# Full-attention stage: row maxima and exponentials over 1024 score columns at a time

### What does this kernel compute?

```
q = rmsnorm_per_head(xn @ Wq) * q_gamma        # 16 heads, 2048 x 64
k, v = split(xn @ Wkv)                         # k normed in the same way
s = q @ k.T                                    # 2048 x 2048 a head
p = exp(s - rowmax(s))
x = x + concat_heads(p @ v / rowsum(p)) @ Wo
```

### What does the change do?

The maxima and the exponentials are taken over two banks (a side, 1024 columns) in one instruction in place of one bank in each. One exponential now raises `exp_sb` by 2 and one maximum waits for both banks of its side. On ACT the order after the first exponentials becomes: high part of bank 2 of the tile before, the stored result, high part of bank 3 of the tile before, and then the exponential of side 1; before, the exponential of bank 2 stood ahead of the high part of bank 3. On DVE the order becomes: maximum of side 0, low parts 2 and 3 of the tile before, maximum of side 1. PE's instructions and their order stay as they were.

```diff
@@ -1357,9 +1357,9 @@
         v2 = sb("v2", [P, NT, 2, 2, DH], F32R)
         p_hi = [sb(f"p_hi{i}", [P, NT, QG, P], F32R) for i in range(2)]
         p_lo = [sb(f"p_lo{i}", [P, NT, QG, P], F32R) for i in range(2)]
-        mx = sb("mx", [P, 2, NKB])
+        mx = sb("mx", [P, 2, 2])
         nm = sb("nm", [P, 2])
-        rs = sb("rs", [P, 4, QG, NKB])
+        rs = sb("rs", [P, 4, QG, 2])
         ri = sb("ri", [P, 2, 2, QG])
         cT = sb("cT", [P, 2, QG * P])
         y = sb("y", [P, NT, P])
@@ -1652,12 +1652,13 @@
             tiles = projected(i) if h2 else ()
             g = result_group(i)
 
-            def exponentials(b):
+            def exponentials(side):
                 neg_max.wait(act, unit(head, i) + 1)
                 pT_ps.wait(act, unit(head, i - 1) * NKB)
-                act.activation(pr[i % 2][:, 512 * b:512 * b + 512], ps[:, b, :], ACT.Exp,
+                act.activation(pr[i % 2][:, 1024 * side:1024 * side + 1024],
+                               ps[:, 2 * side:2 * side + 2, :].rearrange("p b n -> p (b n)"), ACT.Exp,
                                bias=nm[:, i % 2:i % 2 + 1],
-                               accum_out=rs[:, i // QG % 4, i % QG, b:b + 1]).then_inc(exp_sb.sem, 1)
+                               accum_out=rs[:, i // QG % 4, i % QG, side:side + 1]).then_inc(exp_sb.sem, 2)
 
             def high_before(b):
                 if i:
@@ -1675,15 +1676,13 @@
                 store_result(act, head, NGR - 1)
                 continue
             exponentials(0)
-            exponentials(1)
             high_before(2)
             if g is not None:
                 store_result(act, head, g)
-            exponentials(2)
             high_before(3)
+            exponentials(1)
             if tiles:
                 copy_tile(act, pair + 1, tiles[0], 1)
-            exponentials(3)
             if i == 0 and h2 == 0:
 
                 pv_kt.wait(act, head * NGR * NKB)
@@ -1719,8 +1718,8 @@
         for u in range(2):
             for b in range(NKB):
                 low_of(v, 0, u, b)
-        for b in range(NKB):
-            maximum(v, 0, 0, b)
+        for side in range(2):
+            maximum(v, 0, 0, side)
         with v.Fori(0, HP // 2) as hq:
             for e in range(2):
                 for h2 in range(2):
@@ -1760,11 +1759,12 @@
         v.tensor_tensor(p_lo[g % 2][where], ps[:, PT_BANK + b % 2, :].rearrange("p (a c) -> p a c", c=P),
                         p_hi[g % 2][where].bitcast(F32), ALU.subtract).then_inc(p_lo_sb.sem, 1)
 
-    def maximum(v, head, i, b):
-        s_ps.wait(v, unit(head, i) * NKB + b + 1)
-        v.tensor_reduce(mx[:, i % 2, b:b + 1], ps[:, b, :], axis=AX.X, op=ALU.max).then_inc(bank_max.sem, 1)
-        if b == NKB - 1:
-            bank_max.wait(v, unit(head, i) * NKB + NKB)
+    def maximum(v, head, i, side):
+        s_ps.wait(v, unit(head, i) * NKB + 2 * side + 2)
+        v.tensor_reduce(mx[:, i % 2, side:side + 1], ps[:, 2 * side:2 * side + 2, :].rearrange("p b n -> p (b n)"),
+                        axis=AX.X, op=ALU.max).then_inc(bank_max.sem, 1)
+        if side:
+            bank_max.wait(v, unit(head, i) * 2 + 2)
             exp_sb.wait(v, unit(head, i - 1) * NKB)
             v.tensor_reduce(nm[:, i % 2:i % 2 + 1], mx[:, i % 2, :], axis=AX.X, op=ALU.max,
                             negate=True).then_inc(neg_max.sem, 1)
@@ -1796,11 +1796,13 @@
                 low_of(v, head + 1, 1, 2)
                 low_of(v, head + 1, 1, 3)
                 continue
-            for b in range(NKB):
-                if i + 1 < NT:
-                    maximum(v, head, i + 1, b)
-                if i and b in (1, 2):
-                    low_parts(v, head, i - 1, b + 1)
+            if i + 1 < NT:
+                maximum(v, head, i + 1, 0)
+            if i:
+                low_parts(v, head, i - 1, 2)
+                low_parts(v, head, i - 1, 3)
+            if i + 1 < NT:
+                maximum(v, head, i + 1, 1)
             low_parts(v, head, i, 0)
             low_parts(v, head, i, 1)
             if i == NT - 1:
@@ -1812,8 +1814,8 @@
                 sum_squares(v, pair + 1, (i - 4) // 2)
             if h2 and i == 10:
                 mean_squares(v, pair + 1)
-        for b in range(NKB):
-            maximum(v, head + 1, 0, b)
+        for side in range(2):
+            maximum(v, head + 1, 0, side)
         add_result(v, head, NGR - 2)
         add_result(v, head, NGR - 1)
```

### What does the profiler show before the change?

One profiled execution on the slowest core, in us unless ns is written; L12 is line 12 of the kernel. 1 busy time (PEld: TensorE's weight loads), 2 busy tenths in 40 slices (PEclk: granted clock), 3 DMA queues, 4 the chain that ended last, 5 costly groups with the idle time before them and its releaser, 6 DMA issues. The chain is left out here.

```text
span 6521.8 us, 142043 instructions
## 1 busy us (share of the span) xinstructions
PE 5578.1 (86%) x49788; PEld 3877.4 (59%) x49788; DVE 5012.8 (77%) x6239; ACT 3769.5 (58%) x6856; POOL 3423.8 (52%) x2170
## 2 busy tenths in 40 slices
PE   3688888888888868998998999986888888888888
PEld 1455555555555546777777777764555555555555
DVE  4677777777777776887887888886778877778777
ACT  2455545554455536777777777763555555555554
POOL 1667667766666752210210211125777777777777
PEclk7899999999999989999999999998999999999999
DMA  1122121212212120000000000001221222121212
GB/s 37 46 51 65 45 60 50 65 50 56 51 49 67 49 52 2 2 3 2 3 3 1 3 3 1 1 18 55 51 68 45 67 51 65 48 68 49 64 51 61
DMA packets 184952, 257.28 MB, mean 39 GB/s; under 512 B 54984, under 2 KB 79940, under 8 KB 182468
## 3 DMA queue, kind: packets, MB, share of 16 engines
q1 hardware_dynamic: 184516, 251.14, 14.9%
HBM read 44.44 MB, written 1.05 MB: 7 GB/s over the span
## 5 line engine op out<-in xcount | busy, mean ns | idle before, releaser
L1116 DVE TENSOR_TENSOR f_prod<-ps,f_tab 128x2048 f32<-128x2048 f32 x394 | 901.4, 2288 | 459.7 <-ACT f_sq L948 448.5
L758 PE MATMUL ps<-f_wqkv,f_xs 128*128 128x512 f32 x2360 | 1186.8, 627 | 61.5 <-issue 38.1
L1284 POOL TENSOR_TENSOR f_stat<-f_stat,minus_half 128x16 f32<-128x16 f32 x394 | 1154.2, 2929 | 32.8
L1275 POOL TENSOR_TENSOR f_qk<-f_prod 128x512 f32<-128x512 f32 x394 | 504.0, 1279 | 764.5 <-DVE f_prod L1116 592.2
L1128 DVE TENSOR_TENSOR f_qk<-f_qk,f_stat 128x1024 f32<-128x1024 f32 x392 | 706.9, 1813 | 190.0 <-POOL f_stat L1284 188.5
L1765 DVE TENSOR_REDUCE b_mx<-ps 128x1 f32<-128x512 f32 x1028 | 685.6, 688 | 200.0 <-PE ps L1494 193.8
L1641 ACT ACTIVATE b_p_hi<-ps 128x512 fp32r<-128x512 f32 x1024 | 614.3, 600 | 285.0 <-PE ps L1502 273.1
L1760 DVE TENSOR_TENSOR b_p_lo<-ps,b_p_hi 128x512 fp32r<-128x512 f32 x1024 | 684.7, 683 | 53.1 <-ACT b_p_hi L1641 50.5
L1844 POOL TENSOR_TENSOR b_both<-b_qkv 128x1024 f32<-128x1024 f32 x36 | 68.2, 1894 | 1243.5 <-ACT b_qkv L1626 1243.5
L1502 PE MATMUL ps<-ident,b_pr 128*128 128x128 f32 x4096 | 639.0, 279 | 86.2 <-DVE b_p_lo L1760 64.8
L948 ACT ACTIVATE f_sq<-ps 128x1024 f32<-128x1024 f32 x394 | 404.0, 1025 | 521.8 <-PE ps L758 521.8
(11 more groups left out here) (195 smaller groups left out, 11252.0 us busy)
## 6 DMA issues: line engine op xcount, KB each, us to landing
f_vbd<-f_vtok SPq DMA_DIRECT2D x1176, 128.0 KB, 2.3
f_vbd<-f_vtok SPq DMA_DIRECT2D x784, 64.0 KB, 2.0
f_wqkv<-in_Wqkv SPq DMA_DIRECT2D x14, 1536.0 KB, 8.1
f_wo<-in_Wo SPq DMA_DIRECT2D x12, 512.0 KB, 4.0
f_tabs<-in_tabs SPq DMA_DIRECT2D x2, 2048.0 KB
f_w<-in_W SPq DMA_DIRECT2D x12, 341.0 KB, 3.0
f_w<-in_W SPq DMA_DIRECT2D x24, 64.0 KB
b_w<-in_b_Wkv SPq DMA_DIRECT2D x18, 64.0 KB, 2.0
```

What stands on the lines that cost most here:

```text
L758: last = pe.matmul(dst[:, 512 * half:512 * half + 512], xs[:, j * P:(j + 1) * P], w, start=True, stop=True)
L1116: v.tensor_tensor(prod[u][:], src.unsqueeze(2).broadcast_to([P, H, 2, DH]), tab[j % 2][:, u].unsqueeze(1).broadcast_to([P, H, 2, DH]), ALU ...
L1284: pool.tensor_tensor(st, st, minus_half[:, 0:H], ALU.pow).then_inc(rinv.sem, 1)
```

### How fast was the old version?

| what | value |
|---|---|
| median of 3 runs | 6517.33 us (6517.31 to 6531.7) |
| profiled execution, span | 6521.8 us |
| stretch 2480 to 4380 us (the full attention) | 1900.00 us |
| PE busy in it | 1771.58 us |
| DVE busy in it | 1567.51 us |
| ACT busy in it | 1466.11 us |
| granted TensorE clock in it | 0.99 |
| exponential, 512 columns (L1658) | 1024 times, mean 689 ns |
| read of its accumulator (L1658) | 1024 times, mean 209 ns, starts before the exponential's span ends |

### What was predicted before the run?

PE was taken as close to the bound before, and a ring through ACT, PE and DVE of about 8.1 us as longer than PE's plain-tile work after. Losses of 300 + 32, about 330 us, gave 6850 us, range 6710 to 6970.

### What happened to the run time?

The kernel now needs 5.7% more time.

| | before | after |
|---|---|---|
| median of 4 runs | 6524.51 us | 6902.75 us |
| ratio, 95% interval | | 1.0573 [1.055, 1.0597] |
| profiled execution, span | 6521.8 us | 6910.3 us |
| the full attention, its own stretch | 1904 us | 2286 us |
| PE busy in that stretch | 1774.92 us | 1837.17 us |

The stretch runs from the first transpose of queries and keys to the last output projection of the stage. It is 382 us longer, and the profiled spans differ by 388.5 us, so the loss lies in this stage. DVE and ACT did less work in it, 33 and 82 us less, and the kernel is slower all the same.

A forecast was written before the change was run, and what follows sets the result against it.

The forecast's parts named there:

- The cheaper instructions save nothing directly: Full attention, ACT and DVE: a wide exponential about 1.2 us, a wide maximum about 1.2 for 1.38; idle engines, nothing saved directly.
- Score 2 moves by 1.7 us: Query tile: score 2 waits for transpose 3, high part 3 and the wide exponential until 3013.85, not 3012.13; 1.7 us later.
- The ring is about 8.1 us, and plain tiles lose about 1.7 us: Plain tiles: ring through ACT, PE and DVE about 8.1 us, longer than PE's work; each loses about 1.7 us.
- The prediction's own chain of times: Query tile: transpose done 3012.1, high part 3012.7, exponential and read 3013.85, next row maximum about 3017.0 in place of 3014.90.
- The 64 tiles with projections already take 8.1 us of PE work and lose perhaps 0.5 us: Tiles with projections: about 8.1 us of PE work already, so perhaps 0.5 us lost each, 32 us together.
- 176 plain tiles lose 1.7 us each, 300 us: Full attention: some 176 of 256 tiles are plain inner ones and lose about 1.7 us each, 300 us together.
- The other side: Ring has unseen slack, PE stays the bound, cheaper maxima save 0.3 us a tile: 6440 us; faster by over 0.3%: 0.05.

### Why was the prediction right?

**The main cause.** The full attention went from a stage in which PE had little slack to one closed ring of waits: 8.02 us from row maximum to row maximum in the usual tile, in place of 6.3 to 6.7. On that ring ScalarE must copy the high part of bank 3, which waits for a transpose that itself waits for the first half's scores, before it may take the second half's exponential, and only then can scores 2 and 3 be made. PE stands idle for 1.31 us at that place in a usual tile. With that one line of ScalarE's order put back and everything else left as changed, the ratio fell from 1.0573 to 1.0267: more than half of the loss. Width costs as well: a score waits for an exponential of 1024 columns and the row maximum for a maximum of 1024 columns behind the last score. With both orders held as in the change, going from narrow to wide exponentials took the ratio from 1.0177 to 1.0419, and wide maxima took it on to 1.0573. The shares of order and width depend on which is changed first: in ScalarE's old order wide exponentials took the ratio from 1.0141 to 1.0267 only.

**"The cheaper instructions save nothing directly", right.** ACT's busy time in the stage fell by 82 us and DVE's by 33 us, and none of it reached the end. With only the maxima made wide and put in VectorE's new order, the kernel took 1.0141 times as long.

**"Score 2 moves by 1.7 us", right in kind, a little large.** The prediction followed the exponential behind transpose 3 and high part 3, as it ran. Measured from the row maximum, score 2 starts at 5.00 us for 3.51 before: 1.5 us.

**"The ring is about 8.1 us, and plain tiles lose about 1.7 us", right in its path, in part by luck in its number.** The ring is 8.02 us in most tiles. The prediction's own chain of times gave more: the next row maximum at 3017.0 us after one at 3008.62 is 8.4 us, and it wrote 8.1 without a step between. Score 2 stood 0.2 us too late in that chain, and the way from score 2 to the row maximum was put at 3.15 us for 3.03 measured. The wide exponential was put at 1.2 us with its read and shows 1113 ns, the read starting before its end and finishing 0.1 us after it; the wide maximum was put at 1.2 us and takes 1224 ns.

**"The 64 tiles with projections already take 8.1 us of PE work and lose perhaps 0.5 us", wrong, and the loss too small.** The trace before had the intervals themselves: eight such intervals in a row took 56.3 us, 7.04 us each, so 8.1 us of work does not fit into one. After, they take 8.14 us on average, a loss of 1.1 us, and 70 us for the 64 in place of 32. The turn from one head to the next, which was left out, went from 17.9 to 19.34 us, 16 times 1.44 or 23 us.

**"176 plain tiles lose 1.7 us each, 300 us", near, with two errors that offset each other.** They lost 288 us. The first interval of each head, 16 of the 176, lost only 0.5 us. The other 160 lost 280 us, of which some 26 us come from a lowered TensorE clock in 16 of them, which the prediction did not have; without it they lose 1.6 us each. All intervals together lost 381 us in the profiled execution, and the timed runs show 378 (6902.75 - 6524.51). So the forecast, 6850 us, was 53 us low and inside its range of 6710 to 6970 us.

**The other side, a slack in the ring that leaves PE the bound and lets cheaper maxima give 6440 us, did not happen.** The two parts that were put into the kernel before by themselves both cost time: ScalarE's new order 3.5%, the wide maxima 1.4%.

**What the prediction did not see** is that VectorE's new order, low parts 2 and 3 ahead of the second maximum, is a help, because a maximum that waits for the late score no longer stands in front of low part 3. With everything narrow and ScalarE's order alone changed the ratio was 1.0353; with VectorE's order changed as well it was 1.0177. With the exponentials wide, the same reordering took 1.056 (one run) to 1.0419. The change has this order too, so its loss is what remains after that help.

The Trainium skill, page "Perfetto Trace Analysis", section "Optimizing Scalar/DVE Operations", says that grouping operations into larger ones can improve throughput if the engine is saturated, and that where these engines are not saturated but make bubbles on others, "breaking up instructions may allow work to be completed sooner". This case agrees with the second: in the stage ACT was busy 77% and DVE 82% before, and the grouping itself, with the orders held, cost 2.4% for the exponentials and 1.5% for the maxima. No run here shows the first, as neither engine was saturated.

### What carries over to other kernels?

Before you merge small instructions on an engine that has idle time, draw the ring that leads from its result back to its next input: an instruction's end, not its throughput, is what the next engine waits for, and the merge puts off the first half's consumer. Check the same for each reordering that comes with the merge: ask of every instruction on an in-order engine whether it now stands behind one that waits for later work. Read the time of a repeating unit from the trace, for each kind of unit there is, before you add up losses: here matmul times were added up to 8.1 us for a kind of unit that the trace shows at 7.04 us.

### What did the runs show of the hardware that had not been expected?

The longer waits cost some clock. The view by windows gives, for the stretch and its engines, busy time (count), then the granted TensorE clock, DMA share and GB/s; the columns of busy time are PE, PEld, DVE, ACT, POOL. First the whole stage in the changed kernel, then in the kernel before:

```profile
2484.00:4770.00 2286.00, 1837.17 (x11560) 1504.90 (x11560) 1535.74 (x2483) 1384.79 (x2452) 300.80 (x81) 0.97 0.01 2
...
2479.00:4383.00 1904.00, 1774.92 (x11560) 1433.91 (x11559) 1569.19 (x2995) 1466.53 (x3476) 300.90 (x81) 0.99 0.01 2
```

The same 11560 matmuls were busy 62 us longer in the changed kernel, and the granted clock of the stage was 0.97 for 0.99. The turn of a head pair is not where this arose. PE stood still there for 5.77 us before and for 6.14 us after, and the clock of the turn was the same, first before, then after:

```profile
2957.50:2971.20 13.70, 7.08 (x30) 5.45 (x28) 4.61 (x13) 6.92 (x13) 1.65 (x1) 0.75 0.02 5
...
3064.80:3078.30 13.50, 5.68 (x26) 4.26 (x25) 4.30 (x12) 6.96 (x9) 2.37 (x1) 0.75 0.02 5
```

What is new are intervals in the first tiles behind a turn. First one of the kernel before, then two in a row of the changed kernel and the one behind them:

```profile
2971.20:2977.30 6.10, 4.77 (x24) 2.92 (x24) 5.23 (x9) 5.06 (x13) 6.10 (x2) 1.00 0.00 0
...
3357.60:3367.00 9.40, 5.66 (x24) 4.02 (x24) 5.05 (x7) 4.69 (x8) 9.40 (x3) 0.82 0.01 2
3367.00:3377.00 10.00, 6.67 (x24) 4.75 (x24) 5.07 (x8) 4.58 (x8) 1.19 (x1) 0.66 0.00 0
3377.00:3385.10 8.10, 5.82 (x38) 4.88 (x39) 5.04 (x8) 4.81 (x9) 0.00 (x0) 1.00 0.00 0
```

In the two slow ones PE stands still twice each, for about 1.8 us each time, where the kernel before has one pause of about 1.0 us. A granted clock of 0.66 is a mean of stretches at the full 2.4 GHz and at the lower level of 1.2 GHz; a score matmul showed 0.63 us in the lower ones for 0.40 us at full rate. Outside the turns and the first intervals behind them, 18 intervals of the changed kernel have a granted clock under 0.97, and one of the kernel before. The 18 are together 28 us longer than 8.02 us each. So the clock takes about 28 of the 381 us by the intervals of this one execution; no run took the clock apart from the waits. The ring of 8.02 us itself stands in stretches with a granted clock of 1.

The kernel with wide exponentials, narrow maxima and both orders shows the same, at the turn, then behind it and further on:

```profile
3031.00:3038.00 7.00, 6.01 (x20) 4.53 (x20) 4.17 (x7) 4.90 (x6) 4.03 (x1) 0.62 0.00 0
3042.00:3065.00 23.00, 17.28 (x92) 13.24 (x92) 14.98 (x26) 12.97 (x23) 3.77 (x2) 0.85 0.00 0
3065.00:3150.00 85.00, 68.85 (x477) 59.95 (x478) 61.06 (x119) 54.58 (x97) 0.00 (x0) 1.00 0.01 1
```
